# A cross-interaction tower in split precision: layer 0's seventh unit in two matmuls instead of three

### What does this kernel compute?

```python
def _cin_layer(X0, Xi, W, b):              # X0: (1024, 39, 16), Xi: (1024, 39 or 128, 16)
    H = W.shape[0]                         # 128
    Wr = W.reshape(H, X0.shape[1], Xi.shape[1])
    return jnp.einsum('hjk,bjd,bkd->bhd', Wr, X0, Xi) + b[None, :, None]

e = jnp.stack([tbl_0[ids[:, 0]], ..., tbl_38[ids[:, 38]]], axis=1)
Xi = X0 = e
for W, b in ((W0, b0), (W1, b1), (W2, b2)):
    Xi = _cin_layer(X0, Xi, W, b)
    res.append(Xi.sum(axis=2))
h = jnp.concatenate([jnp.concatenate(res, axis=1), dense_ctx], axis=1)
h = jnp.maximum(h @ W_top1 + b_top1, 0.0)
h = jnp.maximum(h @ W_top2 + b_top2, 0.0)
y = h @ W_top3
```

### What does the change do?

For the last unit (t = 6) the weights are laid out anew. The first weight matrix holds the high parts for shifts 18 and 19 and, in the third group, the low part for shift 19: one matmul with z_hi, whose third group repeats shift 19. The second holds the high parts again and, in the third group, the low part for shift 18: one matmul with z_lo, into whose third group GpSimd moves the 39 rows of z_hi of shift 18 by a transfer, issued at slot 27. VectorE or GpSimd writes only the first 78 rows of that z_lo. TensorE waits for the transfer ahead of the second matmul. The weights are prepared by eight more loads and six more operations at the start. The declarations of three buffers' names and four semaphores are left out here.

```diff
@@ -57,6 +57,7 @@
 
 
 STEP = 5
+CROSS_AT = 27
 Z_AT, Z_HI_AT, Z_LO_AT, SUM_AT = -8, -5, -4, 4
 X0_TURN_AT, X0_T_AT, X1_HI_AT, X1_LO_AT = 1, 3, 35, 36
 
@@ -284,7 +298,8 @@
                 eng.wait_ge(z_lo_set, n)
             if not (once(n) and n < Z_RING):
                 eng.wait_ge(z_used, n - Z_RING + 1)
-            eng.tensor_tensor(z_lo[:, b, :], z[:, b, :], z_hi[:, b, :].bitcast(F32),
+            rows = slice(0, LAST_ROWS if t == LAST else PAIRS)
+            eng.tensor_tensor(z_lo[rows, b, :], z[rows, b, :], z_hi[rows, b, :].bitcast(F32),
                               ALU.subtract).then_inc(z_lo_set, 1)
 
         def pairs(eng, k, c, u):
@@ -308,6 +323,12 @@
             sp.dma_start(b2_sb[:, :], b2).then_inc(consts_in, 16)
             sp.dma_start(w0_fwd_raw, w0_fwd).then_inc(w0_in, 16)
             sp.dma_start(w0_rev_raw, w0_rev).then_inc(w0_in, 16)
+            for raw_rows, w0 in ((last_fwd_raw, w0_fwd), (last_rev_raw, w0_rev)):
+                for part, first in ((0, F), (1, 0)):
+                    mine = slice(H * part, H * (part + 1))
+                    unit = slice(H * LAST, H * UNITS)
+                    sp.dma_start(raw_rows[0:LAST_ROWS, mine], w0[0:LAST_ROWS, unit]).then_inc(last_in, 16)
+                    sp.dma_start(raw_rows[LAST_ROWS:, mine], w0[first:first + F, unit]).then_inc(last_in, 16)
             sp.dma_start(w1_raw, w1).then_inc(w1_in, 16)
             sp.dma_start(w2_sb[:, :, :], w2).then_inc(w2_in, 16)
             for t, d in ((bt2[:, :], b_top2), (wt3[:, :], w_top3)):
@@ -434,6 +455,17 @@
                 gp.tensor_tensor(feat_lo[0], feat[:, :, 0:HALF], feat_hi[0].bitcast(F32),
                                  ALU.subtract).then_inc(top_lo, 1)
 
+            def cross_rows(k, c, u):
+
+                if u == CROSS_AT:
+                    n = UNITS * (CHUNKS * k + c) + LAST
+                    b = (c * UNITS + LAST) % Z_RING
+                    gp.wait_ge(z_hi_set, n + 1)
+                    if not (once(n) and n < Z_RING):
+                        gp.wait_ge(z_used, n - Z_RING + 1)
+                    gp.nop(nofuse=True)
+                    gp.dma_start(z_lo[LAST_ROWS:PAIRS, b, :], z_hi[0:F, b, :]).then_inc(z_cross_in, 16)
+
             def block_of(k, gathered, prepares, gathers):
 
                 for p in range(SLOTS):
@@ -444,6 +476,7 @@
                     for ahead, c, u in layer0_at(p):
                         if ahead == 0 or prepares:
                             pairs(gp, k + ahead, c, u)
+                            cross_rows(k + ahead, c, u)
                     f, r = divmod(p - GATHER_FROM, GATHER_STEP)
                     if gathers and r == 0 and f >= 0:
                         if f == 0:
@@ -465,6 +498,7 @@
             gp.wait_ge(ids_in, 16 * 2)
             for f in range(GATHERS_START):
                 gather(f)
+            cross_rows(0, 0, CROSS_AT)
             block_of(0, GATHERS_START, True, True)
             with gp.Fori(1, BLOCKS - 2) as k:
                 block_of(k, GATHERS_FIRST, True, True)
@@ -592,6 +626,14 @@
             act.wait_ge(w0_in, 16 * 2)
             act.wait_ge(w0_folded, 1)
             act.activation(w0_hi[:, :, :].rearrange("p t h -> p (t h)"), w0_fwd_raw, ACT.Copy).then_inc(w0_split, 1)
+            act.wait_ge(last_folded, 1)
+            act.wait_ge(w0_split, 2)
+            for part, w in ((0, w0_hi), (1, w0_lo)):
+                act.activation(w[:, LAST, :], last_fwd_raw[:, H * part:H * (part + 1)], ACT.Copy).then_inc(last_split, 1)
+            act.wait_ge(last_split, 4)
+            for part, w in ((0, w0_hi), (1, w0_lo)):
+                act.activation(w[0:LAST_ROWS, LAST, :], last_fwd_raw[0:LAST_ROWS, H * part:H * (part + 1)],
+                               ACT.Copy).then_inc(last_split, 1)
             act.wait_ge(consts_in, 16 * 4)
             act.activation(b0_d[:, :], b0_sb[:, :], ACT.Copy, scale=float(D)).then_inc(bias_scaled, 1)
             act.activation(b2_d[:, :], b2_sb[:, :], ACT.Copy, scale=float(D)).then_inc(bias_scaled, 1)
@@ -728,6 +770,12 @@
             dve.tensor_tensor(w0_lo[:, :, :].rearrange("p t h -> p (t h)"), w0_fwd_raw,
                               w0_hi[:, :, :].rearrange("p t h -> p (t h)").bitcast(F32),
                               ALU.subtract).then_inc(w0_split, 1)
+            dve.wait_ge(last_in, 16 * 8)
+            dve.tensor_tensor(last_fwd_raw, last_fwd_raw, last_rev_raw, ALU.add).then_inc(last_folded, 1)
+            dve.wait_ge(last_split, 2)
+            for part, w in ((0, w0_hi), (1, w0_lo)):
+                dve.tensor_tensor(w[64:, LAST, :], last_fwd_raw[64:, H * part:H * (part + 1)],
+                                  w[64:, LAST, :].bitcast(F32), ALU.subtract).then_inc(last_split, 1)
             dve.wait_ge(w1_hi_set, 1)
             dve.tensor_tensor(w1_lo[:, :], w1_raw, w1_hi[:, :].bitcast(F32), ALU.subtract).then_inc(w1_split, 1)
             dve.wait_ge(consts_in, 16 * 4)
@@ -792,10 +840,14 @@
                     if t == 0 and not (known and chunk == 0):
                         pe.wait_ge(x1_done, 2 * chunk)
                     pe.wait_ge(z_lo_set, n + 1)
+                    if t == LAST:
+                        pe.matmul(ps_x1[:, :], w0_hi[:, t, :], z_hi[:, b, :], start=False, stop=False)
+                        pe.wait_ge(z_cross_in, 16 * (chunk + 1))
+                        pe.matmul(ps_x1[:, :], w0_lo[:, t, :], z_lo[:, b, :], start=False, stop=True).then_inc(z_used, 1)
+                        return
                     pe.matmul(ps_x1[:, :], w0_hi[:, t, :], z_hi[:, b, :], start=(t == 0), stop=False)
                     pe.matmul(ps_x1[:, :], w0_lo[:, t, :], z_hi[:, b, :], start=False, stop=False)
-                    pe.matmul(ps_x1[:, :], w0_hi[:, t, :], z_lo[:, b, :], start=False,
-                              stop=(t == UNITS - 1)).then_inc(z_used, 1)
+                    pe.matmul(ps_x1[:, :], w0_hi[:, t, :], z_lo[:, b, :], start=False, stop=False).then_inc(z_used, 1)
 
             def sum_over_d(k, s):
 
@@ -858,6 +910,7 @@
             for r in range(ETR):
                 turn(0, r)
             pe.wait_ge(w0_split, 2)
+            pe.wait_ge(last_split, 6)
             for c, u in layer0_first():
                 layer0(0, c, u)
             pe.wait_ge(w1_split, 1)
```

More of the change, by code:

```diff
@@ L76 @@
 HEAD_COLS = HALF - BLOCK_ROWS
+LAST = UNITS - 1
+LAST_ROWS = 2 * F
 def dve_units_before(q):
@@ L171, in cin_tower @@
         w0_rev_raw = raw[0:PAIRS, n_w0:2 * n_w0]
+        at = 2 * n_w0 + COPIES * F * D
+        last_fwd_raw = raw[0:PAIRS, at:at + 2 * H]
+        last_rev_raw = raw[0:PAIRS, at + 2 * H:at + 4 * H]
         ps_t = [bank(f"ps_t{i}") for i in range(T_RING)]
@@ L194, in cin_tower @@
         w0_split = sem("w0_split")
+        last_in = sem("last_in")
+        last_folded = sem("last_folded")
+        last_split = sem("last_split")
         w1_hi_set = sem("w1_hi_set")
@@ L209, in cin_tower @@
         z_lo_set = sem("z_lo_set")
+        z_cross_in = sem("z_cross_in")
         z_used = sem("z_used")
```

### Where does the old version spend its time?

How to read it: one execution, slowest core, us unless ns; L and a number is a source line. 1 busy time by engine, 2 the same in 40 slices (tenths; PEclk the granted TensorE clock), 3 DMA queues, 4 the chain that set the end, 5 groups by cost and what they waited for, 6 DMA issues and landing times. The chain is left out here.

```text
span 1355.4 us, 25867 instructions
## 1 busy us (share of the span) xinstructions
PE 1253.4 (92%) x5784; PEld 1009.7 (74%) x5784; DVE 1130.3 (83%) x2783; ACT 1070.6 (79%) x3052; POOL 880.2 (65%) x758
## 2 busy tenths in 40 slices
PE   0169999999999999999999999999999999999999
PEld 0047777887778877787778777787778877887777
DVE  2059989889987989889988889889988999989980
ACT  2138898788887898788987898878887899878971
POOL 7638858865787658865686748866686845434420
PEclk9959999999999999999999999999999999999999
DMA  6133213221321212221221213211222212211100
GB/s 224 19 89 82 63 47 76 62 52 33 79 70 41 62 46 72 58 51 39 70 73 42 58 39 78 62 47 47 56 73 52 58 36 82 61 45 46 35 16 1
DMA packets 76170, 79.43 MB, mean 59 GB/s; under 512 B 38667, under 2 KB 44939, under 8 KB 75478
## 3 DMA queue, kind: packets, MB, share of 16 engines
q1 hardware_dynamic: 66062, 75.68, 19.8%
q0 software_dynamic: 9984, 2.58, 2.5%
HBM read 11.72 MB, written 0.00 MB: 9 GB/s over the span
## 5 line engine op out<-in xcount | busy, mean ns | idle before, releaser
L574 ACT ACTIVATE terms<-ps_t,x_t 128x128 f32<-128x128 f32 x2560 | 870.1, 557 | 132.9 <-PE ps_t L843 69.6
L708 DVE SCALAR_TENSOR_TENSOR dve_sum<-ps_t,x_t,dve_sum 128x128 f32<-128x128 f32 x1920 | 547.9, 343 | 83.0 <-PE ps_t L843 77.6
L841 PE MATMUL ps_t<-w_hi,x_hi 128*128 128x512 f32 (+1 forms) x1280 | 527.6, 412 | 18.1 <-DVE terms L708 7.7
L843 PE MATMUL ps_t<-w_hi,x_lo 128*128 128x512 f32 (+1 forms) x1280 | 498.4, 389 | 0.0
L842 PE MATMUL ps_t<-w_lo,x_hi 128*128 128x512 f32 (+1 forms) x1280 | 498.2, 389 | 0.0
L287 POOL TENSOR_TENSOR z_lo<-z,z_hi 117x512 fp32r<-117x512 f32 x216 | 281.4, 1303 | 294.5 <-ACT z_hi L518 292.6
L683 DVE TENSOR_REDUCE x<-terms 128x64 f32<-128x1408 f32 x256 | 411.6, 1608 | 0.0
L404 POOL DMA_INDIRECT emb<-in_tbl,ids_cur x312 | 307.2, 985 | 76.2 <-issue 54.7
L841 PEld LDWEIGHTS ps_t<-w_hi,x_hi 128*128 128x128 f32 x1280 | 241.2, 188 | 89.1 <-DVE terms L708 20.8
L276 POOL TENSOR_TENSOR z<-x_shifted,x_copies 117x512 f32<-117x512 f32 x215 | 280.2, 1303 | 32.7 <-DMA x_shifted<-x 31.6
L843 PEld LDWEIGHTS ps_t<-w_hi,x_lo 128*128 128x128 f32 x1280 | 240.7, 188 | 51.3
(11 more groups left out here) (102 smaller groups left out, 560.3 us busy)
## 6 DMA issues: line engine op xcount, KB each, us to landing
x_shifted<-x SPq DMA_DIRECT2D x672, 78.0 KB
x_copies<-x SPq DMA_DIRECT2D x96, 78.0 KB
emb<-in_tbl,ids_cur POOLq DMA_INDIRECT x312
x_diag<-x_t SPq DMA_DIRECT2D x256, 9.8 KB
y_sb<-in_w SPq DMA_DIRECT2D x1, 2496.0 KB, 13.6
w_sb<-in_w SPq DMA_DIRECT2D x1, 2496.0 KB, 19.4
x<-x SPq DMA_DIRECT2D x8, 312.0 KB
x_diag<-in_mask SPq DMA_DIRECT2D x8, 160.0 KB, 3.0
```

The lines of the kernel that those rows point to most:

```text
L574: ins = act.activation(terms[:, s % 2, :, JB * n + x], ps_t[(BANKS * s + q) % T_RING][:, H * x:H * (x + 1)], ACT.Copy, scale=x0_t[:, s, j: ...
L708: dve.scalar_tensor_tensor(to, t_j, x0_t[:, s, j:j + 1], b1_sb[:, :] if n == 0 else mine, ALU.mult, ALU.add).then_inc(dve_steps, 1)
L841: pe.matmul(ps, x1_hi[:, cols], w1_hi[:, js], start=True, stop=False)
L843: pe.matmul(ps, x1_lo[:, cols], w1_hi[:, js], start=False, stop=True).then_inc(bank_done, 1)
```

### How long did it take before?

| what | value |
|---|---|
| median of three runs | 1356.95 us |
| profiled execution, its own time | 1357.53 us |
| span of its trace | 1355.4 us |
| TensorE matmuls busy | 1253.4 us (92%) |
| VectorE busy | 1130.3 us (83%) |
| ScalarE busy | 1070.6 us (79%) |
| GpSimd busy | 880.2 us (65%) |
| one gather issue on GpSimd (line 404), x312 | 985 ns |
| TensorE's waits between 300 and 1270 us, all lines | 17.6 us |
| issue to landing of a load of 19.5 KB, of 160 KB | 1.8 us, 3.0 us |

### What was predicted before the run?

TensorE was taken to bound the kernel, busy 150.05 of 153 us. 1356.95 - 6.3 (matmuls saved) + 1.9 (later start) gave about 1352.5 us, range 1349.0 to 1358.5.

### Faster or slower?

The edit hardly moved the run time (-0.21%).

The median went from 1357.16 us (13 runs, 1356.26 to 1358.68 us but for a disturbed one of 1632 us) to 1354.54 us (13 runs, 1353.23 to 1355.44): 2.6 us less. The ratio of the two is 0.9979, with a 95% interval of 0.9971 to 0.9988. The profiled execution of after has a span of 1351.7 us, against 1355.4.

A forecast was written before the change was run, and what follows sets the result against it.

The forecast's parts named there:

- The worth of one matmul, 0.23 us: One 512-column matmul fewer per chunk on TensorE, valued at the 0.23 us between starts, not its modelled 0.39 us.
- Should come through nearly whole, since TensorE binds: TensorE's saving of 31 x 0.23 = 7.1 us was claimed to reach the kernel's time almost entirely, taken as 6 to 7.
- the steady part: Thirty-one of the 32 chunks, where the dropped matmul was to save 6 to 7 us in all.
- The transfer's wait: TensorE waiting for GpSimd's 39 rows per chunk: called the danger, but expected to be hidden outside chunk 0.
- the tight kind: Chunks with 4.3 us from low parts' end to the unit's first matmul; transfer expected to fit with 0.8 to 2.0 spare.
- The start, 1.9 us: In chunk 0 nothing hides the transfer; x1 was to be read 1.5 to 2 us later, entered as +1.9 us.
- The longer preparation of the weights: At the kernel's start, the added weight work was claimed to end before TensorE's first work at 58 us.
- off the path: GpSimd, 65% busy with long waits for ScalarE, was to absorb 32 us of transfer issues without delaying the kernel.

### Why was the prediction right in direction and too large?

The main cause of the measured outcome: leaving out one matmul per chunk saves TensorE 0.23 us, and in three chunks of four about 0.17 us of it is given back ten slots later, where TensorE waits for VectorE to empty a bank. With that matmul left out and no transfer in its place the kernel gained 2.6 us and not 7.1; with VectorE's sums shortened the same matmul was worth 5.6 us.

- **The time.** Forecast 1352.5 us, 1349.0 to 1358.5; measured 1354.54 us. Faster, as forecast, but by 2.6 us and not by 4.4. In part this is luck: about 1.4 us of it is a pause of GpSimd that went away and that the forecast did not have (below). If every execution of the kernel before has that pause, as the profiles do, the gain without it would be some 1.2 us, less than 0.1%.
- **The worth of one matmul, 0.23 us.** This held: the distance from the matmul ahead of the unit to the one behind it shrank by 0.23 us.
- **"Should come through nearly whole, since TensorE binds".** This step failed. Of the 6 to 7 us forecast for the steady part, the two traces show 2.9: between the third chunk and the last the lead grows by 4.3 us, of which 1.4 is the pause of GpSimd; 2.9 over 29 chunks is 0.10 us a chunk. TensorE was taken to bind because it is busy 150 of 153 us and waits only 17.6 of 970 us. But a matmul is shown as busy for 0.39 us and the next starts 0.23 us after it, so a wait hides behind the busy span in front of it: at the wait for VectorE the profile of before shows 0.18 us idle, while the starts are 0.57 us apart, 0.34 more than free running. The Trainium skill, in "Trainium Kernel Development and Optimization", section Performance Expectations, calls matmul busy time a bad metric for how close a kernel is to its limit, because matmuls are pipelined; the 0.39 against 0.23 us of this trace agree.
- **Two engines set the pace in turn.** In the trace after the change VectorE waits for TensorE at 613 us (0.28 us) and at 637 us (1.85 us); between these, over the end of a chunk, TensorE waits for VectorE (0.34 us at 626 us). The saved matmul, in slot 34, lies in VectorE's stretch. A matmul earlier in the chunk, in slot 19, gained 3.6 us when it was left out, and not the 7 expected of a place outside VectorE's stretch: in one chunk of four the stop for ScalarE's copies right behind it took all 0.24 us. A place for a saving is judged by which engine waits last both before and after it.
- **The transfer's wait.** The forecast took a chunk with 4.3 us between the low parts and the unit's first matmul for the tight kind, with 0.8 to 2.0 us to spare, and nothing was lost there. But it overlooked the tightest kind: in six chunks, among the gathers at a block's end, that distance is 1.66 to 1.81 us before the change. With the 2.8 to 4.0 us that the forecast gave the transfer, TensorE would have waited 0.5 to 1.7 us in these. The transfer was quicker: its issue cost GpSimd 0.56 us where 1 us was estimated, and the weight load that needs the rows starts 2.3 us after the issue began. So the weight load waits about 0.3 us there (0.49 in the first block), and TensorE comes out of the unit 0.05 to 0.11 us late (0.29 in the first block). Two misses cancelled. The exception is the last chunk of all, 0.56 us late (1.03 us between the unit's two matmuls in place of 0.47).
- **The start, 1.9 us.** The forecast had x1 later by 1.5 to 2 us; its own terms (1 us of issue, 1.8 to 3.0 of landing, 0.63 of the last matmul) add up to 1.0 to 2.2. x1 came 1.42 us later, or 1.79 counted from the last unit's high part, so the wait was sized well. Layer 1 started only 0.71 us later (1.08 so counted), because before the change VectorE was held at that point by another unit's product and TensorE waited 2.36 us there anyway. This term was too large by 0.8 to 1.2 us. The longer preparation of the weights (seven operations) ended at 22.2 us, well ahead of TensorE's first work, as forecast.
- **What was not foreseen.** One gather on GpSimd stands still for 3.5 us in the fifth block of the kernel before, and TensorE loses 1.1 to 1.5 us by it. It is in the profiles of the kernel before and of all five kernels tried without the transfer, and in neither of the two with it. So a part of the 2.6 us, about the size of what the transfer costs at the start, at the blocks' ends and in the last chunk, is this pause gone, and not the matmul. GpSimd, which the forecast put off the path for its idle time, is not wholly off it. Why the pause goes was not tried.
- **What stays open.** The profiles' spans differ by 3.7 us and the medians by 2.6. In the two traces the parts are: 0.4 us ahead at the first unit, 0.6 lost to the third chunk, 2.9 gained in the steady part, 1.4 from the pause, 0.5 lost from the last chunk's first unit to the end. The first of these is scatter of the gathers ahead of TensorE, whose first matmul starts between 56.7 and 58.6 us in the eight profiles with no order by edit; the runs of either kernel spread over some 2 us, and the medians were not closed below that.

### What carries over to other kernels?

Before counting on an engine that is "98% busy", look at the distance between starts at the places where it meets another engine; a wait shorter than the overlap of two matmuls does not show as idle, or shows as less than it is. A saving counts only if the next engine to be waited for can use it: find the last wait ahead of the saved work and the first one behind it, and ask which engine had the time between them. Where the pace passes from one engine to another within every chunk, the same matmul is worth 0.05 us in one chunk and 0.23 us in the next.

### What did the runs show of the hardware?

The record of the transfer on GpSimd lasts 0.56 us, but the matmul that needs the rows starts 2.8 us after its beginning (87.89 to 90.67 us). Among the gathers, the weight load starts 2.3 us after it. The two records, of GpSimd and of TensorE's weight loads, after the change:

```profile
690.24 0.58 POOL L467 DMA_DIRECT2D z_lo<-z_hi  x1
```

```profile
692.57 0.19 PEld L846 LDWEIGHTS ps_x<-z_lo,w_lo 117*128 117x128 f32 x1 [0.30 <-DMA z_lo<-z_hi]
```

The Trainium skill says, in "Perfetto Trace Analysis", section "DMA Instruction — SWDGE (GPSIMD)", that the end shown for such an instruction is that of the descriptors' generation and not of the data's movement; these rows agree. In the last chunk the same transfer took 6.1 us to be seen (issued at 1261.44, the matmul at 1267.51 us); the queue of SyncE issues a load of 768 KB 0.13 us after it, and that the two share the DMA engines is argued, not shown.
